# Token mixing beside 66 small experts: projections of 64 keys once a chunk, spread over 128 partitions through DRAM, instead of made in spread form

**Profiler page.** The page is one execution under the profiler, slowest core; times in us unless marked ns, Lnnn a source line. Parts: engine busy times, 40 slices in busy tenths (PEclk is TensorE's granted clock), DMA queues, the critical chain, the costliest instruction groups (busy, mean ns, idle before and its releaser), DMA issues. The chain is left out here.

```text
span 4528.4 us, 88458 instructions
## 1 busy us (share of the span) xinstructions
PE 4021.3 (89%) x34700; PEld 2246.0 (50%) x34700; DVE 3403.1 (75%) x4781; ACT 2979.4 (66%) x4498; POOL 2241.5 (49%) x1443
## 2 busy tenths in 40 slices
PE   6999999999998989996878777897888969999998
PEld 3666666766766654451111211345777443444443
DVE  5888888888884557767889899466777747777777
ACT  2777777777776459963777777783655826555564
POOL 2888878888885013330221110371666635454544
PEclk6999999999999989996899999897999979999999
DMA  2212212221220011100120100331000333434342
GB/s 83 53 45 58 58 38 57 58 49 48 58 48 1 1 48 71 69 7 24 67 72 28 44 22 13 103 128 47 14 14 14 105 103 89 102 90 103 94 104 80
DMA packets 112123, 261.46 MB, mean 58 GB/s; under 512 B 24020, under 2 KB 35668, under 8 KB 110236
## 3 DMA queue, kind: packets, MB, share of 16 engines
q1 hardware_dynamic: 96292, 215.01, 17.3%
q0 software_dynamic: 15424, 40.89, 2.7%
HBM read 170.31 MB, written 49.76 MB: 49 GB/s over the span
## 5 line engine op out<-in xcount | busy, mean ns | idle before, releaser
L522 POOL TENSOR_TENSOR a_prob_low<-a_prob_whole,a_prob_high 128x1024 f16<-128x1024 f32 x512 | 1084.5, 2131 | 276.8 <-ACT a_prob_high L412 274.2
L496 DVE TENSOR_REDUCE a_part_max<-a_top 128x2 f32<-128x1024 f32 x512 | 626.2, 1223 | 218.2 <-PE a_top L323 212.3
L409 ACT ACTIVATE a_prob_whole<-a_score 128x1024 f32<-128x1024 f32 x512 | 525.3, 1026 | 332.2 <-PE a_score L312 320.2
L976 ACT ACTIVATE a_prob<-a_score 128x512 f32<-128x512 f32 x1024 | 533.0, 603 | 255.8 <-PE a_score L915 255.8
L1009 DVE TENSOR_REDUCE a_part_max<-a_side 128x2 f32<-128x1024 f32 x512 | 595.3, 1220 | 68.3 <-PE a_side L886 68.3
L412 ACT ACTIVATE a_prob_high<-a_score 128x1024 f16<-128x1024 f32 x512 | 521.8, 1019 | 0.0
L2166 POOL TENSOR_TENSOR m_lows<-m_scaled,m_high 128x512 f16<-128x512 f32 x264 | 313.3, 1189 | 379.1 <-ACT m_high L2129 378.7
L311 PE MATMUL a_score<-a_qa,a_ka 128*128 128x256 f16 x2048 | 476.2, 273 | 0.0
L312 PE MATMUL a_score<-a_qb,a_kb 128*128 128x256 f16 x2048 | 475.9, 273 | 0.0
L378 PE MATMUL a_o_ps<-a_v,a_prob_high 128*128 128x65 f16 x4096 | 428.1, 193 | 6.2 <-POOL a_prob_low L522 3.4
L380 PE MATMUL a_o_ps<-a_v,a_prob_high 128*128 128x64 f16 x4096 | 426.9, 194 | 0.0
(11 more groups left out here) (485 smaller groups left out, 10313.3 us busy)
## 6 DMA issues: line engine op xcount, KB each, us to landing
m_gate<-gates SPq DMA_DIRECT2D x264, 256.0 KB, 5.0
a_ka<-a_nat_high_k SPq DMA_DIRECT2D x128, 128.0 KB, 2.4
e_gate<-gates SPq DMA_DIRECT2D x8, 2048.0 KB, 7.2
slots<-in_slots SPq DMA_DIRECT2D x19, 520.0 KB, 4.1
a_qa<-a_nat_high_q SPq DMA_DIRECT2D x64, 128.0 KB, 2.4
a_qa<-a_nat_low_q SPq DMA_DIRECT2D x64, 128.0 KB, 2.4
a_qb<-a_nat_high_q SPq DMA_DIRECT2D x64, 128.0 KB, 2.4
a_kb<-a_nat_low_k SPq DMA_DIRECT2D x64, 128.0 KB, 2.4
```

The lines of the kernel that those rows point to most:

```text
L409: eng.activation(prob_whole[:, e % RING, :, :, :], score[:, e % 2, :, :, :], ACT.Exp, scale=scale)
L496: eng.tensor_reduce(part_max[:, i, c, :, qt % 4], top[:, :, :], AX.X, ALU.max).then_inc(max_done, 1)
L522: eng.tensor_tensor(prob_low[:, e % RING, :, :, :], prob_whole[:, e % RING, :, :, :], prob_high[:, e % RING, :, :, :], ALU.subtract).then_ ...
L976: eng.activation(prob[:, e % RING, h, :], score[:, step % SLOTS, :], ACT.Exp).then_inc(exp_done, 1)
```

**Timings so far.**

| | before |
|---|---|
| time, median of 3 (us) | 4528.55 |
| the profiled execution: its time / its span (us) | 4530.23 / 4528.4 |
| TensorE matmul (PE) busy | 4021.3 us, 89% |
| VectorE (DVE) busy | 3403.1 us, 75% |
| ScalarE (ACT) busy | 2979.4 us, 66% |
| GpSimd (POOL) busy | 2241.5 us, 49% |
| from 3905.1 to 4005.4 us (one chunk's period): PE, DVE, ACT, POOL busy | 95.31, 79.59, 57.97, 51.77 us |
| one gate DMA of this stage (`m_gate`, 256 KB), issue to landing, x264 | 5.0 us |
| one gate DMA of an earlier stage (`e_gate`, 2048 KB), issue to landing, x8 | 7.2 us |

**Reference program.**

```python
delta = shifted - x
low = tanh((x + delta * mu_x) @ W_x1).reshape(B, T, 5, 32)
mus = einsum('blnr,dnr->blnd', low, W_x2) + x_bias
xr, xw, xk, xv, xg = [x + delta * mus[:, :, i] for i in range(5)]
r, k = xr @ W_r, xk @ W_k                      # 16 heads x 4 keys = 64
w = -exp(tanh(xw @ W_w1) @ W_w2 + b_w2)        # 64
v, g = xv @ W_v, xg @ W_g                      # 16 heads x 8 values = 128
# a step of the scan; S is heads x 4 keys x 8 values, 512 entries in all
o_t = einsum('bhk,bhkv->bhv', r_t, S) + einsum('bhk,hk,bhk,bhv->bhv', r_t, u, k_t, v_t)
S = exp(w_t)[..., None] * S + k_t[..., :, None] * v_t[..., None, :]
o = group_norm(o, over the 8 values of a head) * gn_w + gn_b
return (o * silu(g)) @ W_o
# experts: 64 (top 8 by sigmoid) and one shared: (silu(x Wg) * (x Wu) * gate) Wd
```

**Patch.**

- w, k and r are made once, on 64 partitions; decay (Exp, then Exp of its negative), k and r go to one tile `keys` of 64 x 3 x 512 f32. A DMA writes it to DRAM (slot 12), a second reads it back into `rep`, 128 x 4 x 3 x 512 f32, each row repeated over eight partitions (slot 13). v is made once; its 128 columns need no repeating.
- The product k v (kv01, kv23) and the product with r (rs01, rs23) run on GpSimd, two groups at a time, in place in `rep`, from slot 24 on. The scans stay on VectorE, in slots 25 to 28.
- The direct term r u k v is made apart: `ruk` on 64 partitions, a matmul with `bonus` that adds the four keys of a head, and a multiply with v (`av`).
- The output is accumulated in PSUM with `center` (identity less the head's mean) as the weight, five matmuls instead of four, so there is no mean matmul, no copy of o and no subtraction. The epsilon goes in as Sqrt's bias, the affine step runs on ScalarE, and the reciprocal is cut in two halves.
- A chunk starts every 33 slots, and the last chunk has no offsets of its own.

```diff
-    START, PERIOD = 12, 34
+    START, PERIOD = 12, 33
...
-             "w0": 8, "w1": 9, "v0": 10, "w2": 11, "w3": 12, "k0": 13, "r0": 14, "v1": 15, "k1": 16, "r1": 17, "o0": 18,
-             "v2": 19, "k2": 20, "r2": 21, "o1": 22, "v3": 23, "k3": 24, "r3": 25, "o2": 26, "g": 27, "o3": 28,
-             "mean": 30, "var": 33, "out": 63}
-    ACT_AT = {"low": 1, "low5": 2, "wt": 6, "ew0": 10, "ew1": 10, "decay0": 10, "decay1": 10, "vs0": 11,
-              "ew2": 13, "ew3": 13, "decay2": 13, "decay3": 13, "vs1": 16, "vs2": 20, "vs3": 24,
-              "gs": 28, "o": 29, "sq": 32, "std": 36}
-    DVE_AT = {"z": -1, "mixed1": 3, "mixed3": 4, "mixed2": 5, "mixed0": 7, "mixed4": 8,
-              "kv0": 14, "carry0": 14, "scan0": 14, "u0": 15, "rs0": 15, "kv1": 17, "carry1": 17, "scan1": 17, "u1": 18, "rs1": 18,
-              "kv2": 21, "carry2": 21, "scan2": 21, "u2": 22, "rs2": 22, "kv3": 25, "carry3": 25, "scan3": 25, "u3": 26, "rs3": 26,
-              "cen": 31, "eps": 34, "rstd": 43, "norm": 45, "affine": 45, "gated": 47, "res": 64}
-    POOL_AT = {"delta": -2, "x1": 3, "x3": 4, "x2": 5, "x0": 7, "x4": 8}
-    LAST = {"std": 35, "rstd": 36, "norm": 36, "affine": 36, "gated": 36, "out": 38, "res": 39}
...
+             "w": 8, "k": 9, "r": 10, "v": 11, "g": 12, "bonus": 13, "o0": 30, "o1": 31, "o2": 32, "o3": 33, "oa": 34,
+             "var": 36, "out": 43}
+    ACT_AT = {"low": 1, "low5": 2, "wt": 6, "ew": 9, "decay": 9, "kc": 10, "rc": 11, "vs": 12, "gs": 13,
+              "sq": 35, "std": 37, "affine": 41}
+    DVE_AT = {"z": -1, "mixed1": 3, "mixed3": 4, "mixed2": 5, "mixed0": 7, "mixed4": 8, "ruk": 12, "av": 14,
+              "carry": 23, "scan0": 25, "scan1": 26, "scan2": 27, "scan3": 28,
+              "rstd0": 38, "rstd1": 39, "norm": 40, "gated": 42, "res": 44}
+    POOL_AT = {"delta": -2, "x1": 3, "x3": 4, "x2": 5, "x0": 7, "x4": 8, "kv01": 24, "kv23": 25, "rs01": 28, "rs23": 30}
+    KEEP_AT, SPREAD_AT = 12, 13
+    W_DECAY, W_K, W_R = 0, 1, 2
...
+        vs = pl.sb("vs", [P, BANK])
+        keys = pl.sb("keys", [KEYS, 3, BANK])
+        rep = pl.sb("rep", [P, GROUPS, 3 * BANK])
+        av = pl.sb("av", [P, BANK])
...
+                    c = (slot - KEEP_AT) // PERIOD
+                    if (slot - KEEP_AT) % PERIOD == 0 and c < CH:
+                        if c:
+                            eng.wait_ge(rep_in, 16 * c)
+                        after_act(eng, "rc", c)
+                        eng.dma_start(keys_d[:, :], keys[:, :, :]).then_inc(keys_out, 16)
+                    c = (slot - SPREAD_AT) // PERIOD
+                    if (slot - SPREAD_AT) % PERIOD == 0 and c < CH:
+                        after_pe(eng, "o3", c - 1)
+                        eng.wait_ge(keys_out, 16 * (c + 1))
+                        eng.dma_start(rep[:, :, :], keys_d.rearrange("(h k) t -> h k t", k=GROUPS).unsqueeze(1).broadcast_to([16, 8, GROUPS, 3 * BANK])).then_inc(rep_in, 16)
...
-                        eng.matmul(o_ps[:, :], const["pick"][:, j, :], rs[:, j % 2, :], start=j == 0, stop=j == GROUPS - 1).then_inc(pe_done, 1)
...
+                        if name == "oa":
+                            after_dve(eng, "av", c)
+                        else:
+                            after_pool(eng, "rs01" if j < 2 else "rs23", c)
+                        eng.matmul(o_ps[:, :], const["center"][:, :], av[:, :] if name == "oa" else rep[:, j, W_R * BANK:(W_R + 1) * BANK],
+                                   start=name == "o0", stop=name == "oa").then_inc(pe_done, 1)
...
+                    elif name == "bonus":
+                        after_dve(eng, "ruk", c)
+                        mm = eng.matmul(dst, const["bonus"][:, :], z[:, :], start=True, stop=True)
...
+                    elif name == "ew":
+                        after_pe(eng, "w", c)
+                        if c:
+                            eng.wait_ge(keys_out, 16 * c)
+                        op = eng.activation(keys[:, W_DECAY, :], work[0:KEYS, bank_of["w", c], :], ACT.Exp, bias=cols[0:KEYS, DB:DB + 1])
+                    elif name == "decay":
+                        after_act(eng, "ew", c)
+                        op = eng.activation(keys[:, W_DECAY, :], keys[:, W_DECAY, :], ACT.Exp, scale=-1.0)
...
+                        op = eng.activation(std[:, :], o_ps[:, :], ACT.Square)
...
+                        op = eng.activation(std[:, :], work[:, bank_of["var", c], :], ACT.Sqrt, bias=cols[:, EPS:EPS + 1])
...
+                        op = eng.activation(cen[:, :], cen[:, :], ACT.Identity, bias=cols[:, GB:GB + 1], scale=cols[:, GW:GW + 1])
...
+                    elif name[0:2] == "kv":
+                        two, own = slice(int(name[2]), int(name[3]) + 1), slice(W_K * BANK, (W_K + 1) * BANK)
+                        eng.wait_ge(rep_in, 16 * (c + 1))
+                        after_act(eng, "vs", c)
+                        op = eng.tensor_tensor(rep[:, two, own], rep[:, two, own], vs[:, :].unsqueeze(1).broadcast_to([P, 2, BANK]), ALU.mult)
+                    elif name[0:2] == "rs":
+                        two, own = slice(int(name[2]), int(name[3]) + 1), slice(W_R * BANK, (W_R + 1) * BANK)
+                        after_dve(eng, f"scan{name[3]}", c)
+                        op = eng.tensor_tensor(rep[:, two, own], rep[:, two, own], st[:, two, 0:BANK], ALU.mult)
...
+                    elif name == "ruk":
+                        after_act(eng, "rc", c)
+                        after_pe(eng, "low5", c)
+                        op = eng.scalar_tensor_tensor(out=z[0:KEYS, :], in0=keys[:, W_R, :], scalar=cols[0:KEYS, U:U + 1],
+                                                      in1=keys[:, W_K, :], op0=ALU.mult, op1=ALU.mult)
+                    elif name == "av":
+                        after_pe(eng, "bonus", c)
+                        after_act(eng, "vs", c)
+                        after_pe(eng, "oa", c - 1)
+                        op = eng.tensor_tensor(av[:, :], work[:, bank_of["bonus", c], :], vs[:, :], ALU.mult)
...
+                        after_pool(eng, "kv01" if j < 2 else "kv23", c)
+                        after_dve(eng, "carry", c)
+                        op = eng.tensor_tensor_scan(st[:, j, 1:BANK + 1], rep[:, j, W_DECAY * BANK:(W_DECAY + 1) * BANK], rep[:, j, W_K * BANK:(W_K + 1) * BANK], st[:, j, 0:1], ALU.mult, ALU.add)
+                    elif name[0:4] == "rstd":
+                        after_act(eng, "std", c)
+                        half = slice(j * BANK // 2, (j + 1) * BANK // 2)
+                        op = eng.reciprocal(std[:, half], std[:, half])
+                    elif name == "norm":
+                        after_dve(eng, "rstd1", c)
+                        after_pe(eng, "oa", c)
                         after_pe(eng, "out", c - 1)
-                        op = eng.tensor_tensor(cen[:, :], oz[:, :], work[:, bank_of["mean", c], :], ALU.subtract)
-                    elif name == "eps":
-                        after_pe(eng, "var", c)
-                        after_dve(eng, "norm", c - 1)
-                        op = eng.tensor_scalar(std[:, :], work[:, bank_of["var", c], :], 1e-5, None, ALU.add)
-                    elif name == "rstd":
-                        after_act(eng, "std", c)
-                        op = eng.reciprocal(std[:, :], std[:, :])
-                    elif name == "norm":
-                        after_dve(eng, "rstd", c)
-                        op = eng.tensor_tensor(cen[:, :], cen[:, :], std[:, :], ALU.mult)
-                    elif name == "affine":
-                        after_dve(eng, "norm", c)
-                        op = eng.tensor_scalar(cen[:, :], cen[:, :], cols[:, GW:GW + 1], cols[:, GB:GB + 1], ALU.mult, ALU.add)
+                        op = eng.tensor_tensor(cen[:, :], o_ps[:, :], std[:, :], ALU.mult)
...
+    blocks3 = (p // 8 == j // 8).astype(np.float32) / 8
...
+        "bonus3": ((p // 4 == j // 8) & (p < 64)).astype(np.float32), "center3": np.eye(P, dtype=np.float32) - blocks3, "blocks3": blocks3,
```

More of the change, by code:

```diff
@@ L1736, in route, with mixing_and_experts @@
         pl.close()
-def mixing_and_experts(nc, stage, res_t, xn_t, d, gates_d, w_d, ident, w_route, out_d, out_in):
+def mixing_and_experts(nc, stage, res_t, xn_t, d, gates_d, keys_d, w_d, ident, w_route, out_d, out_in):
     GROUPS = 4
@@ L1784, in mixing_and_experts @@
     pe_no, act_no, dve_no, pool_no = numbered(pe_jobs), numbered(act_jobs), numbered(dve_jobs), numbered(pool_jobs)
-    banked = [job for job in pe_no if job[0] not in ("o0", "o1", "o2", "o3")]
+    banked = [job for job in pe_no if job[0] not in ("o0", "o1", "o2", "o3", "oa")]
     bank_of = {job: i % 2 for i, job in enumerate(banked)}
@@ L1790, in mixing_and_experts @@
         pl = Place(nc, ctx, stage)
-        shape = {"cols": [P, 20], "w_x1": [P, 2, P], "w_x2": [P, 5, P], "w_w1": [P, P], "w_w2": [P, GROUPS, P], "w_r": [P, GROUPS, P], "w_k": [P, GROUPS, P], "w_v": [P, GROUPS, P],
```

(172 more changed lines are left out.)

22 lines of the change are left out of this document (6 added, 16 removed).

**Outcome.** The edit hardly moved the run time (-0.17%).

| | before | after |
|---|---|---|
| time, median of 20 runs each (us) | 4528.45 (4525.44 to 4538.87) | 4524.52 (4515.95 to 4531.49) |
| ratio, 95% interval | | 0.9983 (0.9977 to 0.9989) |
| the profiled execution: its time / span (us) | 4530.23 / 4528.4 | 4518.22 / 4516.4 |
| 3745 to 4500 us: PE / DVE / ACT / POOL busy (us) | 716.81 / 593.42 / 430.82 / 377.74 | 663.74 / 536.31 / 385.18 / 467.32 |
| the same stretch: granted clock, DMA share | 1.00, 0.38 | 0.96, 0.58 |

The change is faster by 0.17% (8 us by the ratio, 4 us by the medians), where 48 us were forecast and 4450 to 4512 us was the range. The work did fall: the busiest engine has 53 us less to do in the same 755 us. The time came back as waiting. The page of the kernel after shows the load on the other side: GpSimd and DMA.

The account below looks back on a forecast made before the run. TensorE was taken as the bound: 82.1 us of work plus waits of 5, 1, 1.5 and 2 us give 91.5 us a period. That saves 47 us over 264 steps, plus 2 in the first chunk: 4480 us, between 4450 and 4512.

Parts of the forecast that it names:

- the floor of a period: TensorE's work in one chunk: 33 slots of f16 matmuls, 64.0 us, plus 21 f32 matmuls, 18.1 us, together 82.1 us.
- A period becomes 91.5 us: One chunk of 33 slots, TensorE's work plus expected waits: 91.5 us, or 2.77 us a slot against 2.95.
- four scans in a row: VectorE's scans in four successive slots without f32 matmuls need about 3.2 us in each, delaying PE: 5 us a chunk.
- late products: kv01 and kv23 coming late from GpSimd: 1 us a chunk.
- the reciprocals: The two half reciprocals, 3.35 us together, standing beside mixed2: 1.5 us a chunk.
- the Exp and Sqrt turns: ScalarE's one Exp and one Sqrt turn in each chunk: 2 us.
- the terms put at 5 + 1: Waits a chunk: 5 us for the four successive scans and 1 us for kv01 and kv23 late from GpSimd.
- the terms put at 1.5 + 2: Waits a chunk: 1.5 us for the half reciprocals and 2 us for the one Exp and one Sqrt turn.
- The spread lands in 11 to 15 us: The 3 MB DMA into `rep` should take 11 to 15 us, well inside its 11 slots; 2048 KB took 7.2 us.
- The strongest way to the other side: Spread holds the DMA queue, gate rows and `rep` late: 8 us a chunk, 64 in all, 4544 us; slower given 0.03.
- GpSimd's products at twice 1.27 us: GpSimd gains four ops a chunk, each estimated at twice 1.27 us, 10 us a chunk.
- none of the engines the busiest: VectorE (about 10 us a chunk less), ScalarE (less work) and GpSimd (10 us more): none becomes the busiest engine.

**Why the prediction was wrong.**

The main cause of the small gain is that the gate rows of the experts, and in two of the eight chunks their weights, came late, behind the new 3 MB spread in the same DMA queue, in a stretch of slots that the change itself had made short. With one more gate buffer (room made by two pairs of tiles that share memory), so that rows and weights are asked for six slots earlier, and the same work computed and moved, the kernel took 4480.19 us instead of 4524.52: 44 of the 48 us that had been forecast were lost there. In the profiled execution PE was idle for 28.5 us behind late rows and 13.9 us behind late weights.

- *The mixing's f32 matmuls fall from 32 to 21 a chunk and the floor of a period from 93.5 to 82.1 us: right.* PE's busy time from 3700 us to the end fell by 61 us, and by 70.5 with one more gate buffer, where the clock hardly fell; 88 f32 matmuls of 0.86 us are 76. Undisturbed slots ran at 1.94 and 2.80 us.
- *A period becomes 91.5 us, with 5 us for four scans in a row, 1 for late products, 1.5 for the reciprocals and 2 for the Exp and Sqrt turns: right as a sum, in part by luck.* With rows and weights in time it was 92.0 us, mean of seven chunks. Slots 26 to 29, which hold the scans' delay, take 14.5 us against 4 x 1.94 = 7.8: 6.7 us for the terms put at 5 + 1. Slots 0 to 13, with the reciprocals and the Exp and Sqrt turns, take 43.8 us against 14 x 1.94 + 18 x 0.86 = 42.6: 1.2 us for the terms put at 1.5 + 2. Slots 14 to 25, for which the sum had nothing, take 25.2 against 23.3: 1.9 us.
- *The spread lands in 11 to 15 us, well inside its 11 slots: this step failed.* The size was not far off (15.7 us of transfers, over 17.1 us after the issue) and the spread itself was hardly waited for. What was left out, and stood in the sum as nothing, is who shares the queue. It carries 1.5 MB of gate rows every six slots. Before, six slots lasted 16.8 us and each DMA of rows landed within 7.2. Now six slots without f32 matmuls last about 12.5 us, and a DMA of rows took up to 16.9: a group of six that was issued from 7.3 us after the spread on was complete 18 us later, 4.3 us after VectorE wanted it. In the profiled execution VectorE waited 26.2 us for gate rows, six times, and ScalarE 14.5 us for weights, twice.
- *The strongest way to the other side was that gate rows and spread come late, 8 us a chunk, 4544 us in all.* For the gate rows that was the mechanism; the weights were not named, and the spread was not late. It cost about 5.3 us a chunk (97.3 against 92.0), and it was wrongly treated as unlikely, with 7 in 100 for all outcomes that are not faster by over 0.2%, and no part of it in the sum. Even a part of it belonged in the range's upper end.
- *The spread's cost is not in its bytes alone.* The kernel before, with the same 3 MB a chunk added in two halves four slots apart, took 4530.06 us, 0.9998 of its own time. Queue and bytes are the same; the slots there are 2.80 us long, and rows can pass between the halves. Which of the two counts more was not tried, but an estimate from the lengths speaks for the slots: from slot 13 to 25 the queue has to move one spread and two groups of gate rows. The spread took 15.7 us for 3 MB, so 1.5 MB of rows take about 7.9 at that rate: 31.5 us of transfers, and more where weights are due. Twelve slots of 2.80 us last 33.6 us, twelve of 1.94 to 2.35 us about 25.
- *GpSimd's products at twice 1.27 us, none of the engines the busiest: right on the time of one, but not free.* They took 2.2 and 2.6 us on average. With only a quarter of the spread after the first chunk the kernel took 4484.21 us; with the products also cut to 16 columns of 512 it took 4463.11, 21 us less, and the scan's median fell from 1.94 to 1.28 us. Of the 6.7 us above in slots 26 to 29, 2.3 went with the products.

The Trainium skill, "DMA: Bandwidth & Descriptors", section "Queues, rings and completion order", says that on each DMA engine the descriptors of one queue are consumed in ring order. The trace agrees: with rows issued 7.3 us behind a spread, the first of their packets started 8.1 us after the first issue, just after the last packet of the spread had started, and a DMA of rows took up to 16.9 us, against 7.2 in the kernel before.

**What to carry to other kernels.**

A transfer that is off the critical path still delays every prefetch behind it in its queue. Add up all bytes that the queue has to move in the stretch between an issue and its use, and compare that with the length of the stretch *after* the change, not before: taking matmuls out of slots also takes away the time that covered the loads. Where the sum doesn't fit locally but fits over the period, a deeper prefetch (here one more buffer and weights issued earlier, together worth 44 us) brings the gain that the engines' rows promised.

**What the runs showed of the hardware.**

The clock turns a stall into a longer one. After PE had been idle for 4.65 us the granted clock was 0.51 for some 5 us (1.2 instead of 2.4 GHz), so that some ten matmuls followed each other every 0.43 us instead of 0.215, about 2 us on top.

The same scan of 128 x 512 f32 took 1.28 us (median) with GpSimd's products cut short and up to 3.50 us beside a whole product, and the product of 128 x 1024 itself stretched from 2.36 to 3.28 us. The scan of 3.50 us, at 3871.51, had a product of 2.35 us inside it, which leaves 1.15 us, about a scan alone. It is not a matter of these products only: with them cut short one scan still took 3.32 us, beside GpSimd's split of the weights (128 x 1152, 2.37 us). In all these runs both inputs of the scan lie in SBUF.

The Trainium skill, "SBUF — State Buffer", section "Who interferes with whom", says that a VectorE instruction with two SBUF inputs contends with a GpSimd instruction that reads SBUF, and that the shared ports are an exclusive lock. The trace agrees as far as either side gets longer when they overlap, the longest scan by 2.22 us beside a product of 2.35; which access is the contended one was not tried.
